# A second staging buffer for the weight loads of a transformer layer

### What does this kernel compute?

```python
q = (x @ Wq)...; k = (x @ Wk)...; v = (x @ Wv)...      # x is layernormed, d = 1024
q = rope(q) * scaling; k = rope(k)
probs = softmax(q k^T)                                 # 2 x 16 half-heads of 32
w = probs[:, :, 0] - lam * probs[:, :, 1]
attn = w @ v; attn = attn * rms(attn) * g * (1 - LAMBDA_INIT)
x = x + attn @ Wo
out = x + ffn(layernorm(x))                            # top-2 gating, two experts
```

### What was edited?

The second staging buffer is the first half of `xbuf[0]`. Even pieces go to `wstage`, odd ones to `xbuf[0]`. The branches for a scale and for GpSimd, which no call used, are gone.

```diff
-    def load_weight_bf16(w_dram, dest, scale_ap=None, eng="vector",
-                         dest_free=(), gg_wait=()):
-        csem = s_dve if eng == "vector" else s_pool
+    def load_weight_bf16(w_dram, dest, dest_free=()):
+        bufs = [wstage[0][:, :], xbuf[0][:, 0:512]]
+        bl = [wstage_last[0], (s_dve, last_apply[0])]
         last = 0
         for ch in range(2 * NCH):
             c, hh = ch // 2, ch % 2
-            b = 0
-            ldw = DMA("sync", wstage[b][:, :],
+            b = ch % 2
+            ldw = DMA("sync", bufs[b],
                       w_dram[c * 128:(c + 1) * 128, hh * 512:(hh + 1) * 512], s_ld,
-                      waits=[wstage_last[b]])
+                      waits=[bl[b]])
             dcol = c * D + hh * 512
...
+            w = [(s_ld, ldw)] + list(dest_free if ch < 2 else ())
+            last = V(lambda v, dcol=dcol, b=b: v.tensor_scalar(
+                dest[:, dcol:dcol + 512], bufs[b], 1.0, None, op0=ALU.mult), waits=w)
+            bl[b] = (s_dve, last)
+        wstage_last[0] = bl[0]
+        last_apply[0] = max(last_apply[0], last)
         return last
```

### Where does the old version spend its time?

One profiled execution on the slowest core, in us unless ns is written; L12 is line 12 of the kernel. 1 busy time (PEld: TensorE's weight loads), 2 busy tenths in 40 slices (PEclk: granted clock), 3 DMA queues, 4 the chain that ended last, 5 costly groups with the idle time before them and its releaser, 6 DMA issues.

```text
span 4300.6 us, 48530 instructions; the slowest of 8 cores (4278.6 to 4300.6 us)
## 1 busy us (share of the span) xinstructions
PE 3113.7 (72%) x16100; PEld 936.2 (22%) x16100; DVE 1108.5 (26%) x2063; ACT 2550.2 (59%) x3590; POOL 179.0 (4%) x212
## 2 busy tenths in 40 slices
PE   1525645788888888788887888888788888625598
PEld 0212222212212212222222222222222222113332
DVE  3737754611111111111111111111111111124422
ACT  1313320067877877878778787877878787613311
POOL 0213320000000000000000000000000000000000
PEclk9858878968978888989889898988989898866799
DMA  2223332100000000000000000000000000032201
GB/s 75 76 80 107 108 84 57 45 1 2 3 2 2 3 2 2 3 2 3 2 2 3 2 3 2 3 2 2 3 2 3 2 3 2 3 93 77 66 35 44
DMA packets 96042, 108.20 MB, mean 25 GB/s; under 512 B 57780, under 2 KB 70198, under 8 KB 95800
## 3 DMA queue, kind: packets, MB, share of 16 engines
q1 hardware_dynamic: 88888, 84.11, 6.7%
q0 software_dynamic: 6912, 20.98, 1.7%
HBM read 84.09 MB, written 20.97 MB: 24 GB/s over the span
## 4 chain that ended last, share of the span: by engine, by line
PE 45%; ACT 25%; issue 10%; DMA 9%; DVE 9%; POOL 2%; ACTq 1%; DVEq 0%; SPq 0%; POOLq 0%
ACT pt L709 24%; PE psA L687 11%; PE psS L674 10%; PE psZ L697 7%; PE pp L299 4%; PE psE L1051 3%; PE psZ L616 2%; DMA wst<-w 2%; PE psE L1056 2%; PE psZ L628 2%; POOL pb_ L313 1%; DMA xqb<-xq 1%; DMA wst<-wo 1%; DMA wstage<-wq 1%; DVE stat L238 1%
## 5 line engine op out<-in xcount | busy, mean ns | idle before, releaser
L709 ACT ACTIVATE pt<-psS,mneg_bc 128x1024 bf16<-128x1024 f32 x2048 | 2195.4, 1110 | 619.2 <-PE psS L679 615.2
L687 PE MATMUL psA<-pt,Vtm 128*64 128x512 bf16 x1984 | 865.9, 436 | 474.4 <-ACT pt L709 435.2
L692 PE MATMUL psA<-pt,Vtm 128*64 128x512 bf16 x1984 | 905.2, 456 | 0.0
L701 PE MATMUL psZ<-pt,ones64b_s 128*64 128x512 bf16 x1984 | 867.7, 437 | 0.0
L674 PE MATMUL psS<-Qfm,Kfm 32*128 32x512 bf16 x2048 | 865.2, 428 | 1.5 <-DVE Lmat L570 1.5
L679 PE MATMUL psS<-Qfm,Kfm 32*128 32x512 bf16 x2048 | 865.5, 428 | 0.0
L697 PE MATMUL psZ<-pt,ones64b_s 128*64 128x512 bf16 x1984 | 865.3, 436 | 0.0
L687 PEld LDWEIGHTS psA<-pt,Vtm 128*64 128x64 bf16 x1984 | 220.1, 111 | 1082.1 <-issue 1082.1
L608 DVE RECIPROCAL zrbuf<-psZ 128x512 f32<-128x512 f32 x64 | 214.9, 3357 | 874.9 <-PE psZ L729 874.9
L674 PEld LDWEIGHTS psS<-Qfm,Kfm 32*128 32x128 bf16 x2048 | 183.9, 92 | 1067.9 <-issue 1067.9
L299 PE MATMUL pp<-wbuf,hfmb 128*128 128x512 bf16 x1280 | 348.8, 435 | 58.3 <-DMA hfmb<-hfm_s 50.9
(11 more groups left out here) (143 smaller groups left out, 2269.5 us busy)
## 6 DMA issues: line engine op xcount, KB each, us to landing
xbuf<-x SPq DMA_DIRECT2D x32, 512.0 KB
xbuf<-xq SPq DMA_DIRECT2D x16, 512.0 KB
hfm_s<-hfmb POOLq DMA_DIRECT2D x32, 256.0 KB, 3.2
hfmb<-hfm_s SPq DMA_DIRECT2D x32, 256.0 KB
xqb<-xq SPq DMA_DIRECT2D x16, 512.0 KB
wst<-w SPq DMA_DIRECT2D x32, 256.0 KB
out<-ybuf POOLq DMA_DIRECT2D x16, 512.0 KB, 2.9
wstage<-wq SPq DMA_DIRECT2D x16, 256.0 KB
```

The source lines that it names most:

```text
L687: T(lambda t, jj=jj, pm=pm, d=d, aset=aset: t.matmul(psA[aset][0:64, :], Vtm[:, jj * D + d * 64: jj * D + d * 64 + 64], pt[:, pm * 1024: p ...
L692: T(lambda t, jj=jj, pm=pm, d=d, aset=aset: t.matmul(psA[aset][64:128, :], Vtm[:, jj * D + d * 64: jj * D + d * 64 + 64], pt[:, pm * 1024 ...
L701: prog.op("tensor", lambda t, jj=jj, pm=pm, aset=aset: t.matmul(psZ[aset][64:128, :], ones64b[:, :], pt[:, pm * 1024 + 512: pm * 1024 + 1024],
L709: A(lambda sc, p=p: sc.activation(pt[:, p * 1024: p * 1024 + 1024], psS[:, p * 1024: p * 1024 + 1024], AF.Exp, bias=mneg_bc[:, 0:1], scale ...
```

### How long did it take before?

| | us |
|---|---|
| median of 2 runs | 4313.81 |
| the two runs | 4304.16, 4323.46 |
| the profiled execution, its own time | 4302.09 |
| its span on the slowest core (the cores: 4278.6 to 4300.6) | 4300.6 |
| TensorE busy | 3113.7 |
| ScalarE busy | 2550.2 |
| VectorE busy | 1108.5 |

### Faster or slower?

The edit saved 0.53% of the run time.

The kernel before took 4307.67 us (median of 26 runs), the changed one 4289.41 us (median of 27, 4276.1 to 4306.2). The ratio is 0.9947, 95% interval 0.9931 to 0.9962: 0.53% shorter, or some 23 us of 4308. The means, 4312.1 and 4289.2 us, lie 23 us apart, the two medians only 18.3. The gain is clear of the noise and well within 2%.

What follows compares the result with a forecast made beforehand. Chains of short loads, with TensorE idle, were taken to bound three stretches; gains of 7.4, 9.6 and 10.1 us, 27 in sum, took the 4313.8 us median to 4287, set at 4284 given a 4302 us profiled execution, range 4266 to 4305.

Steps and rivals of the forecast that it cites:

- What bounds the stretch: Loads of Wq, Wk and Wv: three stretches of some 50 us, TensorE idle, paced by a chain of short loads.
- The price of a cast: In each weight load, every cast costs the chain 0.53 us a piece; with two buffers casts hide under the next load.
- The load ahead of the first cast: At Wk and Wv, a second piece can be there by the first cast, so one whole load leaves the chain.
- The wait that the change adds: Behind Wq and Wk, the x load reuses the second buffer and must wait for the last cast, 0.53 us.
- The sum: Forecast gains of the three weight loads: Wq 7.4 us, Wk 9.6 us, Wv 10.1 us, 27 us in sum.
- All that follows starts earlier: Everything after the weight loads was to start earlier, by 27 us in sum, with nothing added.
- the loads are bound by the common rate of the cores: Rival at the weight loads: eight cores' common rate keeps landings 3.2 us apart, so the time stays at 4314 us.
- a lower clock in the long attention stage: Rival in attention: a slightly lower clock there could hide the gain; no size given.
- The number: Whole kernel: forecast 4284 us, range 4266 to 4305; chance 0.98 of staying within 2%.

### Why was the prediction right, and where a term was off?

**Main cause.** The changed kernel is faster by 0.53% (ratio 0.9947, interval 0.9931 to 0.9962) because the load of a weight piece no longer waits for the cast of the piece before it. With both buffers kept but that wait put back, the first read of `hfm_s`, which ends the third weight load, came at 674.8 us, against 674.2 with one buffer and 650.1 in the changed kernel, and the ratio was 1.0023 (0.9995 to 1.005).

**What bounds the stretch.** The prediction took the three weight loads for chains of load, cast, load, with TensorE idle. That held. With every piece cast twice, the second cast waiting for the first, the three stretches together grew by 24.8 us with one buffer, and by 2.0 us with two.

**The price of a cast.** The prediction put it at 0.53 us a piece: 0.51 from the start of the cast to the issue of the next load, and an estimated 0.02 from the landing to the cast. In the trace of the changed kernel the next load is issued 0.03 us after a cast starts where it was 0.51 (0.025 and 0.510 averaged over all cores and pieces), so one hidden cast gives 0.485 us. By its own estimate the 0.02 before the cast isn't saved: that time still passes between the landing and the next issue.

**The load ahead of the first cast.** For Wk and Wv the first cast has to wait for the last products of the pass before, and a second piece was expected to be there by then. It was: on core 1 its load is issued at 234.33, the first two casts start at 237.60 and 237.94. With only the first two loads of each weight free to run ahead, the Wk stretch fell from 54.1 to 51.5 us and the Wv stretch from 54.4 to 51.3, 5.7 us in sum; two loads of 2.7 us make 5.4.

**The wait that the change adds.** The x load behind Wq and Wk has to wait for the last cast, since it reuses the second buffer. It does, 0.51 us (275.63 to 276.14 on core 1). With the two buffers kept and the wait for the cast put back, it is what makes the first two stretches 0.6 us longer than with one buffer.

**The sum.** 7.4 + 9.6 + 10.1 = 27 us were forecast; by the means of the eight cores the stretches gained 6.4 + 8.8 + 8.9 = 24.1 us. Three terms make up the 2.9 us between them. The largest is the cast: 41 of them at 0.485 and not 0.53 us are 1.8 us. The next is the load, which was taken to keep its length: from its issue to the start of its cast it took 2.70 us before and 2.72 after (mean of all cores and pieces), 0.8 us for 44 loads. The third is the read of `hfm_s`, taken to follow the last landing as before: it is issued 0.45 us after the last cast starts, where it was 0.14, which is 0.3 us. What lengthens the loads and holds up this read wasn't tried.

A page has a figure for such a load: the Trainium skill, "DMA: Bandwidth & Descriptors", section "Anatomy of one DMA — SWDGE (gpsimd) path", gives a fit of about 2.0 us fixed plus the bytes over 436,000 per us, most of the fixed part being the receipt from the target memory. It was fitted to transfers issued by GpSimd. For 256 KB it makes an estimate of 2.6 us, three quarters of it fixed; the trace, with loads issued by SyncE, has 2.4 to 3.0 us from issue to cast, 2.7 in the mean, and agrees in size. By that rule a chain of such loads is mostly one of latencies. The runs fit that, since the loads kept their length within 0.02 us while their distance went from 3.2 to 2.7 and 3.7 us, but none changed the size of a load, so the split into a fixed part and a part by the byte isn't shown here.

**All that follows starts earlier.** It does: the Q pass (from x load to the Wk load) takes 170.8 us before and 170.7 after, the K pass 327.9 both times. The median core span was 4288.1 us for the kernel before (32 runs of 8 cores, those beside the experiments) and 4264.4 us for the changed one (28 runs of 8 cores): 23.7 us, as the stretches have it.

**The rivals in the prediction.** One was that the loads are bound by the common rate of the cores, with landings staying 3.2 us apart. They moved to 2.7 us apart. The other was a lower clock in the long attention stage that hides the gain. The mean granted clock over all cores and runs was 0.847 before and 0.849 after, so the change brought no lower clock. The small rise needs no cause of its own: while a weight is loaded TensorE stands idle at a granted clock of 0.50 (0.00 us busy from 630 to 670 us before), and 24 us less of that lift the mean by 0.002. A lower clock does show in single executions, below.

**The number.** The forecast of 4284 us lies 5 us under the 4289.41 measured, and part of that nearness is luck. It rested on a median of only two runs, 4313.8 us, which was 6 us above the 4307.67 of 26 runs, while the gain was put 3 us too high. From 4307.67 the same sum gives 4281 us.

### What carries over to other kernels?

In a chain of load, cast, load, price the hand-over from the cast to the issue of the next load, not the cast's share of busy time: here 48 casts of 0.43 us, 0.5% of the span, stood in series with the loads, and a second buffer took nearly all of them off the path. The 45 us that each weight still takes are 16 loads of 2.7 us, or 14 behind the first two, each waiting for the one before; whether loads that overlap would shorten them wasn't tried. When an idle buffer of a later stage serves as the second one, check what its next real user then waits for; here that was 0.5 us twice. A gain of half a per cent is best read at marks inside the trace, such as the issue of the first load of the next stage, averaged over the cores: they separated 5 us from none where the time of the slowest core had an interval of 10 us either way. Read the stretch between two marks and not one mark alone, which also carries what earlier stages gained or lost.

### What did the runs show of the hardware that was not expected?

In some executions the four cores of one die run most of the V pass, the third projection, at a lower granted clock. In the profiled execution of the changed kernel, windows within that pass, first core 1, then core 5 (stretch, us, PE busy and instructions, granted clock, DMA share, GB/s):

```profile
core 1: us, PE busy (x), PEclk, DMA share, GB/s
665.00:715.00 50.00, 38.28 (x164) 1.00 0.21 48
740.00:780.00 40.00, 32.46 (x117) 0.81 0.17 40
...
core 5: us, PE busy (x), PEclk, DMA share, GB/s
665.00:715.00 50.00, 38.27 (x164) 1.00 0.20 46
740.00:780.00 40.00, 30.88 (x133) 1.00 0.20 47
```

Single products of the pass on core 1, at its start, from 665 to 715 us and from 740 to 820 us (shortest/median/longest in ns, first and last start):

```profile
L292 PE MATMUL pp<-wbuf,hfmb x8: 582/631/631, 652.9 to 655.8; 128*128 128x512 bf16 x8
L292 PE MATMUL pp<-wbuf,hfmb x137: 379/379/390, 667.0 to 714.8; 128*128 128x512 bf16 x137
L292 PE MATMUL pp<-wbuf,hfmb x197: 435/437/438, 739.7 to 820.0; 128*128 128x512 bf16 x197
```

The casts that drain the pass, line views of the same two cores (first and last start in us):

```profile
L508 DVE CAST Vtm<-pp x32: 671/672/673, 660.7 to 857.9; 128x512 bf16<-128x512 f32 x32
...
L508 DVE CAST Vtm<-pp x32: 671/671/673, 662.8 to 843.2; 128x512 bf16<-128x512 f32 x32
```

From its first to its last such cast the pass took 197.2 us on core 1 and 180.4 on core 5; the other three cores of die 0 took 196.9 to 197.2. The 0.81 is neither of the two levels, 1.00 (2.4 GHz) and 0.50 (1.2 GHz). It isn't a mix of them over the stretch either: a product takes 631 ns at the start of the pass, while the clock still stands at 0.50, 379 at 1.00, and all 197 between 740 and 820 us took 435 to 438. From start to start such products stand 0.43 us apart at 0.50, 0.22 at 1.00, and evenly 0.26 at 0.81. Before the clock fell the two cores had done the same work, 164 TensorE instructions in 50 us. These 17 us are the larger part of why the slowest spans of the profiled executions of the kernel before and of the changed one differ by only 9.9 us (4300.6 and 4290.7), though the three weight loads are 24 us shorter. The change isn't their cause: with the two buffers kept and the wait for the cast put back, cores 0 and 4 of the profiled execution differed in the same way, now with die 1 the slow one.

```profile
core 0: us, PE busy (x), PEclk, DMA share, GB/s
690.00:860.00 170.00, 131.52 (x561) 1.00 0.20 45
...
core 4: us, PE busy (x), PEclk, DMA share, GB/s
690.00:860.00 170.00, 135.13 (x487) 0.84 0.18 42
```

In the profiled executions of the kernel before and of the other three experiments all eight cores had 0.97 to 1.00 between 700 and 830 us. What starts such an episode stays open.

The slowest core can also have another reason. With only the first two loads of each weight free to run ahead, core 6 was the slowest of its execution with 4316.1 us and core 0 took 4275.2, though both had 1.00 in the V pass; from 900 to 2000 us, in attention, core 6 had a mean clock of 0.79 and core 0 had 0.87. In about half of the runs, with and without the change, at least one core had a mean clock under 0.84 over its span, and in the changed kernel cores at 0.853 averaged 4258.4 us and those at 0.833 averaged 4300.5 us. So the time of the slowest core scatters more than the gain of 24 us.
